# POOL's gathers of a pass released in five groups of 6, 7, 6, 7 and 6 instead of eight groups of 4

## The chip, the cores and the metric

One core of a Trainium2 chip runs the whole kernel. The metric is the device time of one execution in microseconds (us), the median over three runs; lower is better.

## What is computed

A batch of 2048 samples goes through the top of a recommendation model. For every sample 26 table rows of 128 floats are looked up, stacked with the dense vector to 27 vectors, all pairs of them are multiplied (upper triangle), and three dense layers follow:

```python
combined = jnp.concatenate([dense_output[:, None, :], embeddings], axis=1)   # (2048, 27, 128)
interactions = jnp.einsum('bfd,bgd->bfg', combined, combined)
z = concatenate([dense_output, interactions[:, iu, ju]])                     # iu, ju: triu, k=1
h = jnp.concatenate([z, r_dense_output], axis=1)
h = jnp.maximum(h @ W_top1 + b_top1, 0.0)
h = jnp.maximum(h @ W_top2 + b_top2, 0.0)
y = h @ W_top3
```

## The kernel before, in words

The batch is cut into 16 tiles of 128 samples, and two tiles make a pass: eight passes, numbered b = 0 to 7 here as in the code. The two tiles of a pass are called i = 0 and i = 1.

The lookups go two ways. Ten small tables lie in SBUF, split in a high and a low part, and TensorE (PE) looks their rows up by one-hot matrices that VectorE (DVE) makes (L516): these are ten "units" of 16 matmuls (20 for the last; `unit`, L642 to L653), each in two halves, and every half ends with an increment of `onehot_used`. The other 16 tables are gathered from HBM by POOL: `gather` (L301 to L307) issues one indirect DMA of 128 rows for each table, 16 slots for a tile and so 32 gathers in a pass. Slots 4g to 4g+3 of tile i count up the semaphore `gathered[i][g]`; PE waits for it before the four transposes of that quarter (`transposes`, L655 to L662), and ScalarE (ACT) copies these from PSUM.

PE's program for one pass is written out by hand (L768 to L804). In order: unit 0; the transposes of quarters 0 and 1 of tile 0; units 1 and 2; those of quarters 2 and 3; turns of the pass before (L688); unit 3; turns; unit 4; the second layer of two passes ago (L759); unit 5; `turn_pairs`; units 6 and 7; the transposes of quarters 0 and 1 of tile 1; unit 8; those of quarters 2 and 3; half of the first layer (L724); unit 9; the other half; and at the end the **gram stage**, `gram_products` (L664 to L678): for each of two tiles and two halves, products of one sample each with 26 columns (512 matmul instructions with 512 weight loads in a pass). Each quarter of the gram stage ends with an increment of `gram_ready`.

POOL's program is a loop over the passes 1 to 6 (L344 to L348), with pass 0 and pass 7 written out beside it. In pass b it gathers tile 1 of the same pass first and then tile 0 of the next one, each as four groups of four. Ahead of every group `released` (L312 to L325) waits for a point of PE's work; group (i, g) below is group g of tile i:

- (1, 0): the third of the four gram quarters of the pass before, and the ids of the tile (L315, L316)
- (1, 1): the end of unit 1; (1, 2): two turns (after the transposes of tile 0); (1, 3): the end of unit 4
- (0, 0): the end of unit 5, and the ids; (0, 1): the end of unit 7; (0, 2): all transposes of the pass; (0, 3): the end of unit 9

A slot may be overwritten as soon as its transposes are done. Those of tile 1 are done by the third quarter of the pass before's gram stage, and those of tile 0 in the first quarter of the pass. SyncE (SP) waits for all gathers of a tile before it loads the next ids into the same place (L271 to L273, L282 to L284). `gather_begun` is counted up at each wait and read by nobody.

Of the kernel before, what the change touches and what calls it, by code (L numbers as in the profile page):

```python
# [27 lines left out]
GATHERED = [t for t in range(TABLES) if t not in ONEHOT_TABLES]  # L28
ONE, GATH = len(ONEHOT_TABLES), len(GATHERED)
# [5 lines left out]
HALVES = 2  # L35
HALF = [c // HALVES for c in CHUNKS]
ONEHOT_BUFFERS = 4
UNIT_HALVES = HALVES * ONE


GROUP = 4
GROUPS = [range(s, s + GROUP) for s in range(0, GATH, GROUP)]
assert GATH % GROUP == 0
NG = len(GROUPS)
FIRST_ONEHOT = 1 + GATH
# [15 lines left out]
NT = len(TURNS)  # L61
# [29 lines left out]
def build(nc, dense_t, ids, ids_t, tables, w1, w2, b2, w3, y):  # L91
# [7 lines left out]
    with ctx:  # L99
        def sb(name, shape, dt=f32):  # L100
            return ctx.enter_context(nc.sbuf_tensor(name, shape, dt))

        def sem(name):
            return ctx.enter_context(nc.semaphore(name))

        emb = sb("emb", [P, 2, GATH, D])
        emb_t = sb("emb_t", [P, 2, P, SPAN])
        ids_sb = sb("ids_sb", [P, 2, TABLES], i32)
# [44 lines left out]
        oh_ps = [ctx.enter_context(nc.psum_tensor(f"oh_ps{k}", [P, 2, PAIR], f32)) for k in range(2)]  # L153
        tr_ps = [ctx.enter_context(nc.psum_tensor(f"tr_ps{k}", [P, GROUP, P], f32)) for k in range(2)]
        h2_last = oh_ps[0][:, :, :].rearrange("p a n -> p (a n)")
# [6 lines left out]
        gathered = [[sem(f"gathered{i}_{g}") for g in range(NG)] for i in range(2)]  # L162
# [20 lines left out]
        onehot_used = sem("onehot_used")  # L183
# [6 lines left out]
        turned = sem("turned")  # L190
# [16 lines left out]
        gather_begun, turn_begun = sem("gather_begun"), sem("turn_begun")  # L207

        LAST = STEPS - 1
# [14 lines left out]
        def _(sp):  # L224
            def load_ids(tile, i):
                sp.dma_start(ids_sb[:, i:i + 1, :], ids_v[:, bass.ds(tile, 1), :]).then_inc(ids_ready[i], 16)
# [14 lines left out]
            for u in range(ONE):  # L241
# [3 lines left out]
                if u + 1 == ONE:  # L245
                    for g in range(NG):
                        sp.wait_ge(gathered[0][g], 16 * GROUP)
                    load_ids(2, 0)
# [18 lines left out]
            def next_loads(b):  # L267
# [3 lines left out]
                for g in range(NG):  # L271
                    sp.wait_ge(gathered[1][g], b * (16 * GROUP))
                load_ids(b * 2 + 1, 1)  # L273
# [4 lines left out]
            with sp.Fori(1, LAST) as b:  # L278
# [3 lines left out]
                for g in range(NG):  # L282
                    sp.wait_ge(gathered[0][g], b * (16 * GROUP) + 16 * GROUP)
                load_ids(b * 2 + 2, 0)  # L284
# [6 lines left out]
        @block.gpsimd  # L291
        def _(pool):
            pool.memset(ident[:, :], 0.0).then_inc(zeroed, 1)
            pool.memset(zero[:, :], 0.0).then_inc(consts_made, 1)
            for c in row_i:
                pool.iota(row_i[c][:, :], pattern=[[1, c]], base=0, channel_multiplier=c).then_inc(consts_made, 1)
            pool.wait_ge(zeroed, 1)
            pool.affine_select(out=ident[:, :], in_=ident[:, :], compare_op=ALU.not_equal, fill=1.0, base=0,
                               pattern=[[-1, P]], channel_multiplier=1).then_inc(consts_made, 1)

            def gather(i, g):  # L301
                for s in GROUPS[g]:
                    t = GATHERED[s]
                    pool.indirect_dma_start(  # L304
                        emb[:, i, s, :], None, tables[t],
                        bass.IndirectOffsetOnAxis(ap=ids_sb[:, i, t:t + 1], axis=0),
                    ).then_inc(gathered[i][g], 16)  # L307

            def after_unit(b, u):
                pool.wait_ge(onehot_used, b * UNIT_HALVES + HALVES * (u + 1))  # L310

            def released(b, g, i):  # L312

                if (i, g) == (1, 0):
                    pool.wait_ge(gram_ready, b * 4 - 1)  # L315
                    pool.wait_ge(ids_ready[1], b * 16 + 16)  # L316
                elif (i, g) == (1, 2):
                    pool.wait_ge(turned, b * NT + (2 - NT))
                elif (i, g) == (0, 2):
                    pool.wait_ge(transposed, b * (2 * NG) + 2 * NG)  # L320
                else:
                    after_unit(b, {(1, 1): 1, (1, 3): 4, (0, 0): 5, (0, 1): 7, (0, 3): 9}[i, g])
                if (i, g) == (0, 0):
                    pool.wait_ge(ids_ready[0], b * 16 + 32)
                pool.sem_inc(gather_begun, 1)  # L325

            pool.wait_ge(ids_ready[0], 16)
            for g in range(NG):
                gather(0, g)
            pool.wait_ge(ids_ready[1], 16)  # L330
            for g in range(NG):
                if g == 0:
                    pool.wait_ge(lo_made, OWN_HOMES)
                    pool.sem_inc(gather_begun, 1)
                gather(1, g)
            pool.wait_ge(ids_ready[0], 32)
            for g in range(NG):
                if g == 2:
                    pool.wait_ge(transposed, 2 * NG)
                else:  # L340
                    after_unit(0, {0: 7, 1: 8, 3: 9}[g])
                pool.sem_inc(gather_begun, 1)
                gather(0, g)
            with pool.Fori(1, LAST) as b:  # L344
                for i in (1, 0):
                    for g in range(NG):
                        released(b, g, i)
                        gather(i, g)  # L348
            for g in range(NG):
                released(LAST, g, 1)  # L350
                gather(1, g)


        @block.scalar
# [284 lines left out]
        def _(pe):  # L639
# [15 lines left out]
            def transposes(b, i, g):  # L655
                pe.wait_ge(gathered[i][g], b * (16 * GROUP) + 16 * GROUP)
                n = i * NG + g
                if g > 1:
                    pe.wait_ge(slots_moved, b * (2 * NG) + (n - 1 + AHEAD))
                for k, s in enumerate(GROUPS[g]):  # L660
                    t = pe.transpose(tr_ps[g % 2][:, k, :], emb[:, i, s, :], ident[:, :])  # L661
# [198 lines left out]
```

## Time and profile before

| | |
|---|---|
| median of three runs | 393.64 us (393.28 to 394.01) |
| the profiled execution | 392.23 us, its span 390.4 us |
| mean granted clock of TensorE, as a share of full | 0.973 |
| PE busy | 345.7 us, 89% of the span |
| DVE busy | 244.0 us, 62% |
| ACT busy | 148.3 us, 38% |
| POOL busy | 248.6 us, 64% |
| DMA, mean over the span | 92 GB/s |

How to read it: times inside the execution count from the first instruction of the span. A busy PE in this view is not a PE at its peak, since a matmul's record reaches over the next ones. The share of a whole span mixes stages that have different limits, so the rows below are of single stages.

### The profile page before, as it was taken

Reading aid. Unit: us, or ns where it says so; the run is one execution under the profiler, and the core shown is the slowest. Engines: PE = TensorE matmul, PEld = TensorE weight load, DVE = VectorE, ACT = ScalarE, POOL = GpSimd, SP = SyncE. Lnnn points to the kernel's source line nnn. Section 1 sums busy time; section 2 is a strip of 40 time slices with the busy share of each in tenths; the row PEclk is TensorE's granted clock in tenths of the full one; section 3 lists DMA queues with packets and bytes.
Section 4 is the critical chain, followed back from the end, with each engine's and each line's share of the span. In section 5 each row is a group of like instructions: output and inputs, shape, how many; then the busy total and the mean of one; then the engine's idle time right before and its main releaser. Section 6 shows DMA issues by size and latency. Waiting matters only on the chain.

```text
span 390.4 us, 15159 instructions
## 1 busy us (share of the span) xinstructions
PE 345.7 (89%) x6472; PEld 329.1 (84%) x6472; DVE 244.0 (62%) x306; ACT 148.3 (38%) x303; POOL 248.6 (64%) x265
## 2 busy tenths in 40 slices
PE   0466835799999999999999999999999999999995
PEld 0466824699979998999989998999989998999995
DVE  4769817189266784659367766479366846677133
ACT  2445522263335342433335233524235224534321
POOL 5757778757775777577766776677756776670000
PEclk9989869699999999999999999999999999999999
DMA  7986882324332332333332332332332332120000
GB/s 174 239 172 181 232 295 64 79 65 104 83 94 69 81 82 79 84 96 86 82 89 70 78 109 67 79 90 81 82 88 69 91 99 56 45 54 7 0 2 1
DMA packets 20607, 36.05 MB, mean 92 GB/s; under 512 B 7698, under 2 KB 9490, under 8 KB 20596
## 3 DMA queue, kind: packets, MB, share of 16 engines
q1 hardware_dynamic: 12260, 18.84, 17.7%
q0 software_dynamic: 8192, 16.79, 17.7%
q10 hardware_dynamic: 144, 0.26, 0.5%
q8 instruction: 7, 0.11, 0.1%
q14 instruction: 4, 0.03, 0.0%
HBM read 35.87 MB, written 0.01 MB: 92 GB/s over the span
## 4 chain that ended last, share of the span: by engine, by line
PE 82%; DMA 6%; issue 4%; POOL 3%; DVE 3%; ACT 2%; SPq 0%; DVEq 0%
PE oh_ps L650 39%; PE work_ps L676 13%; PE work_ps L724 10%; PE tr_ps L661 7%; PE work_ps L759 5%; DMA emb<-table,ids_sb 4%; PE work_ps L688 3%; POOL emb L304 3%; PE work_ps L705 1%; DVE onehot L516 1%; DMA gram<-table 1%; PE work_ps L697 1%; PE oh_ps L759 1%; DMA ids_sb<-ids 1%; PE work_ps L701 1%
## 5 line engine op out<-in xcount | busy, mean ns | idle before, releaser
L304 POOL DMA_INDIRECT emb<-table,ids_sb x256 | 247.7, 968 | 102.1 <-issue 74.0
L516 DVE TENSOR_TENSOR onehot<-ids_b,rows_ps 125x1024 fp32r<-125x1024 int32 (+1 forms) x160 | 190.6, 1241 | 30.8 <-PE oh_ps L650 25.6
L650 PE MATMUL oh_ps<-onehot,hi 125*128 125x256 f32 x656 | 172.9, 300 | 18.7 <-DVE lo L529 13.0
L650 PE MATMUL oh_ps<-onehot,lo 125*128 125x256 f32 x656 | 165.6, 288 | 0.0
L650 PEld LDWEIGHTS oh_ps<-onehot,hi 125*128 125x128 f32 x656 | 129.1, 197 | 24.5 <-issue 19.8
L650 PEld LDWEIGHTS oh_ps<-onehot,lo 125*128 125x128 f32 x656 | 129.5, 197 | 0.0
L368 ACT ACTIVATE emb_t<-oh_ps 128x256 f32<-128x256 f32 x80 | 51.1, 641 | 107.4 <-PE oh_ps L650 105.8
L676 PE MATMUL work_ps<-emb_t 128*32 128x26 f32 x4096 | 52.2, 196 | 9.6 <-issue 5.9
L676 PEld LDWEIGHTS work_ps<-emb_t 128*32 128x32 f32 x4096 | 45.2, 110 | 16.8 <-issue 12.1
L384 ACT ACTIVATE emb_t<-tr_ps 128x512 f32<-128x512 f32 x64 | 43.3, 744 | 8.9 <-PE tr_ps L661 8.9
L661 PE MATMUL tr_ps<-ident,emb 128*128 128x128 f32 x256 | 34.8, 278 | 12.1 <-DMA emb<-table,ids_sb 12.1
L661 PEld LDWEIGHTS tr_ps<-ident,emb 128*128 128x128 f32 x256 | 29.4, 143 | 13.2 <-issue 8.3
L556 DVE SCALAR_TENSOR_TENSOR top_in<-work_ps,top_in 128x512 fp32r<-128x512 f32 x14 | 9.6, 689 | 48.1 <-ACT top_in L411 48.1
L724 PE MATMUL work_ps<-top_in,w_hi 128*128 128x256 f32 x168 | 33.4, 282 | 0.0
L389 ACT ACTIVATE gram<-work_ps 128x416 f32<-128x416 f32 x32 | 16.6, 518 | 44.0 <-PE work_ps L676 44.0
L724 PEld LDWEIGHTS work_ps<-top_in,w_hi 128*128 128x128 f32 x168 | 27.3, 189 | 0.0
L411 ACT ACTIVATE top_in<-work_ps 128x512 fp32r<-128x512 f32 x14 | 8.4, 597 | 42.2 <-PE work_ps L724 42.2
L724 PE MATMUL work_ps<-top_in,w_lo 128*128 128x256 f32 x84 | 23.6, 281 | 0.0
L759 PE MATMUL work_ps<-w_hi,top_in 128*128 128x256 f32 x112 | 21.3, 283 | 0.7 <-DVE top_in L556 0.7
L540 DVE COPY pairs<-work_ps 128x40 f32<-128x40 f32 (+4 forms) x40 | 6.6, 216 | 19.9 <-PE work_ps L688 19.9
L759 PEld LDWEIGHTS work_ps<-w_hi,top_in 128*128 128x128 f32 x112 | 17.9, 190 | 0.9 <-DVE top_in L556 0.9
L724 PEld LDWEIGHTS work_ps<-top_in,w_lo 128*128 128x128 f32 x84 | 16.0, 190 | 0.0
(77 smaller groups left out, 230.3 us busy)
## 6 DMA issues: line engine op xcount, KB each, us to landing
ids_b<-ids_t SPq DMA_DIRECT2D x39, 256.0 KB, 3.4
emb<-table,ids_sb POOLq DMA_INDIRECT x256
emb_t<-table SPq DMA_DIRECT2D x3, 448.0 KB
dense_sb<-dense_t SPq DMA_DIRECT2D x8, 128.0 KB
emb<-table SPq DMA_DIRECT2D x2, 448.0 KB
gram<-table SPq DMA_DIRECT2D x2, 448.0 KB
pairs<-table SPq DMA_DIRECT2D x2, 448.0 KB
gram<-w SPq DMA_DIRECT2D x1, 768.0 KB, 5.8
```

The costliest lines, as they stand in the source:

```text
L304: pool.indirect_dma_start(emb[:, i, s, :], None, tables[t], bass.IndirectOffsetOnAxis(ap=ids_sb[:, i, t:t + 1], axis=0),).then_inc(gathere ...
L368: act.activation(emb_t[:, :, :, FIRST_ONEHOT + u], oh_ps[u % 2][:, 0, :].rearrange("d (t p) -> d t p", t=2), ACT.Copy)\
L384: act.activation(emb_t[:, i, :, 1 + GROUP * g:1 + GROUP * (g + 1)], tr_ps[g % 2][:, :, :].rearrange("d f p -> d p f"), ACT.Copy).then_inc( ...
L389: act.activation(gram[:, :, i, u * HALF_QUADS:(u + 1) * HALF_QUADS], work_ps[GRAM_BANK[i][u]].rearrange("r (q g) -> r g q", g=SPAN)[:, 0:S ...
L516: dve.tensor_tensor(onehot[:, n % ONEHOT_BUFFERS, 0:h, :], ids_b[0:CHUNK_ROWS, u, :].unsqueeze(1).to_broadcast([CHUNK_ROWS, h, PAIR]), row ...
L556: dve.scalar_tensor_tensor(lo_part, (h1_last[f] if last else work_ps[H1_BANK[f]]).rearrange("p (a n) -> p a n", a=2), 0.0, hi_part.bitcast ...
L650: mm = pe.matmul(oh_ps[u % 2][:, 0, :], part[:, CHUNK_BASE[u] + chunk, :], onehot[:, (HALVES * u + s) % ONEHOT_BUFFERS, c, :], start=chunk ...
L661: t = pe.transpose(tr_ps[g % 2][:, k, :], emb[:, i, s, :], ident[:, :])
L676: mm = pe.matmul(work_ps[GRAM_BANK[i][u]][j * SPAN:(j + 1) * SPAN, q * SPAN:q * SPAN + SIDE], emb_t[:, i, sample, :], emb_t[:, i, sample, ...
L688: t = pe.transpose(work_ps[TURN_BANK[n]][:, k * P:(k + 1) * P], gram[:, 2 * m:2 * m + 2, :, :].rearrange("f a t q -> f (a t q)"), ident[:, :])
L724: mm = pe.matmul(h1_out(n), w1_sb[w][:, k, n * P:(n + 1) * P], dense_in[:, x, :] if k == 3 else pairs_in[x][:, k, :], start=(k, n, w, x) = ...
L759: mm = pe.matmul((h2_last if last else work_ps[H2_BANK])[:, t * H2:(t + 1) * H2], h1_in[x][k][:, t * P:(t + 1) * P], w2_sb[w][:, k, :], st ...
```

## The change

The groups no longer follow the quarters of a tile. `gather` now issues one slot, and a pass is cut before slots (1, 0), (1, 6), (1, 13), (0, 3) and (0, 10), with a wait ahead of each: the gram quarter as before, the end of unit 2, the end of unit 4, the middle of unit 7, and all transposes. The group from (1, 13) runs over the border from tile 1 to tile 0; there only the wait for the ids stands ahead of (0, 0). The order of the 32 gathers, and what each counts up, stay. In pass 0, where the next tile 0 is gathered, four waits become two: the end of unit 7 and all transposes.

```diff
+PARTS = [(1, 0), (1, 6), (1, 13), (0, 3), (0, 10)]
...
-            def gather(i, g):
-                for s in GROUPS[g]:
...
-                    ).then_inc(gathered[i][g], 16)
+            def gather(i, s):
+                t = GATHERED[s]
...
+                ).then_inc(gathered[i][s // GROUP], 16)
...
-                if (i, g) == (1, 0):
+                if (i, s) == (1, 0):
                     pool.wait_ge(gram_ready, b * 4 - 1)
                     pool.wait_ge(ids_ready[1], b * 16 + 16)
-                elif (i, g) == (1, 2):
-                    pool.wait_ge(turned, b * NT + (2 - NT))
-                elif (i, g) == (0, 2):
+                elif (i, s) == (1, 6):
+                    halves_used(b, HALVES * 3)
+                elif (i, s) == (1, 13):
+                    halves_used(b, HALVES * 5)
+                elif (i, s) == (0, 3):
+                    halves_used(b, HALVES * 7 + 1)
+                elif (i, s) == (0, 10):
                     pool.wait_ge(transposed, b * (2 * NG) + 2 * NG)
-                else:
-                    after_unit(b, {(1, 1): 1, (1, 3): 4, (0, 0): 5, (0, 1): 7, (0, 3): 9}[i, g])
-                if (i, g) == (0, 0):
+                if (i, s) == (0, 0):
                     pool.wait_ge(ids_ready[0], b * 16 + 32)
-                pool.sem_inc(gather_begun, 1)
+                if (i, s) in PARTS or s == 0:
+                    pool.sem_inc(gather_begun, 1)
...
-            for g in range(NG):
-                if g == 2:
+            for s in range(GATH):
+                if s == 0:
+                    halves_used(0, HALVES * 8)
+                if s == 6:
                     pool.wait_ge(transposed, 2 * NG)
-                else:
-                    after_unit(0, {0: 7, 1: 8, 3: 9}[g])
...
             with pool.Fori(1, LAST) as b:
                 for i in (1, 0):
-                    for g in range(NG):
-                        released(b, g, i)
-                        gather(i, g)
+                    for s in range(GATH):
+                        released(b, i, s)
+                        gather(i, s)
```

## Rows read from the trace of the kernel before

**Rows 1.** The page: the chain that ended last, and POOL's group of instructions.

```profile
PE 82%; DMA 6%; issue 4%; POOL 3%; DVE 3%; ACT 2%; SPq 0%; DVEq 0%
...
L304 POOL DMA_INDIRECT emb<-table,ids_sb x256 | 247.7, 968 | 102.1 <-issue 74.0
```

**Rows 2.** Windows by stage: passes 5, 7 up to gram, gram stages of 5, 7, 1.

```profile
core 0: us, PE busy (x) PEld busy (x) DVE busy (x) ACT busy (x) POOL busy (x), PEclk, DMA share, GB/s
245.10:280.90 35.80, 35.78 (x305) 34.76 (x309) 22.96 (x31) 14.04 (x31) 25.80 (x29) 1.00 0.33 85
280.90:288.00 7.10, 6.42 (x513) 5.52 (x513) 5.39 (x6) 2.46 (x5) 4.43 (x5) 1.00 0.29 75
330.80:366.60 35.80, 35.75 (x301) 34.71 (x305) 22.90 (x30) 14.06 (x31) 14.38 (x16) 1.00 0.11 29
366.60:371.20 4.60, 4.60 (x514) 4.54 (x513) 1.02 (x2) 2.46 (x5) 0.00 (x0) 1.00 0.00 0
108.20:116.50 8.30, 7.45 (x513) 6.11 (x512) 5.47 (x7) 2.46 (x5) 6.17 (x8) 1.00 0.37 88
```

**Rows 3.** Short windows inside gram stages; the 0.10 us ones count PE's L676 alone.

```profile
284.60:285.30 0.70, 0.57 (x33) 0.38 (x27) 0.70 (x2) 0.00 (x0) 0.70 (x1) 1.00 0.28 83
285.60:286.00 0.40, 0.40 (x70) 0.40 (x62) 0.40 (x1) 0.25 (x1) 0.00 (x0) 1.00 0.67 164
...
281.40:281.50 0.10, 0.10 (x9) 1.00 0.17 41
...
285.10:285.20 0.10, 0.04 (x5) 1.00 0.77 246
...
153.10:153.20 0.10, 0.09 (x7) 1.00 0.00 0
```

**Rows 4.** The chain that ended last: first pieces of gram stages 1, 2, 5, 7, next units.

```profile
108.27 0.89 PE work_ps L676 x55
...
116.52 0.50 PE oh_ps L650 x2
...
152.24 0.88 PE work_ps L676 x62
...
159.37 0.73 PE oh_ps L650 x4
...
280.89 1.27 PE work_ps L676 x74
...
288.00 1.09 PE oh_ps L650 x7
...
366.62 4.58 PE work_ps L676 x329
```

**Rows 5.** Timeline of POOL: slots (1, 4) and (0, 15) of pass 5, (1, 0) after.

```profile
250.89 0.94 POOL L304 DMA_INDIRECT emb<-table,ids_sb  x1 [1.77 <-PE oh_ps L650]
...
284.59 0.94 POOL L304 DMA_INDIRECT emb<-table,ids_sb  x1 [0.30 <-issue]
...
287.28 0.94 POOL L304 DMA_INDIRECT emb<-table,ids_sb  x1 [1.75 <-PE work_ps L676]
```

**Rows 6.** Timeline of ACT, PE and POOL at the gates of passes 5, 2, 1.

```profile
250.12 0.66 ACT L368 ACTIVATE emb_t<-oh_ps 128x256 f32<-128x256 f32 x1 [1.01 <-PE oh_ps L650]
...
252.04 0.62 ACT L368 ACTIVATE emb_t<-oh_ps 128x256 f32<-128x256 f32 x1 [0.77 <-PE oh_ps L650]
...
267.32 0.28 PE L650 MATMUL oh_ps<-onehot,lo 125*128 125x256 f32 x1
...
121.52 0.66 ACT L368 ACTIVATE emb_t<-oh_ps 128x256 f32<-128x256 f32 x1 [1.02 <-PE oh_ps L650]
...
123.05 0.94 POOL L304 DMA_INDIRECT emb<-table,ids_sb  x1 [2.09 <-PE oh_ps L650]
...
123.44 0.62 ACT L368 ACTIVATE emb_t<-oh_ps 128x256 f32<-128x256 f32 x1 [0.77 <-PE oh_ps L650]
...
82.81 0.64 ACT L368 ACTIVATE emb_t<-oh_ps 128x256 f32<-128x256 f32 x1 [1.38 <-PE oh_ps L650]
...
83.58 0.94 POOL L304 DMA_INDIRECT emb<-table,ids_sb  x1 [0.30 <-issue]
```

More of the change, by code:

```diff
@@ L299, in _ @@
                                pattern=[[-1, P]], channel_multiplier=1).then_inc(consts_made, 1)
-            def gather(i, g):
-                for s in GROUPS[g]:
[L303 to L306, printed above, removed]
-                    ).then_inc(gathered[i][g], 16)
-            def after_unit(b, u):
-                pool.wait_ge(onehot_used, b * UNIT_HALVES + HALVES * (u + 1))
@@ L312, in released, with halves_used @@
-            def released(b, g, i):
-                if (i, g) == (1, 0):
+            def gather(i, s):
+                t = GATHERED[s]
+                pool.indirect_dma_start(
+                    emb[:, i, s, :], None, tables[t],
+                    bass.IndirectOffsetOnAxis(ap=ids_sb[:, i, t:t + 1], axis=0),
+                ).then_inc(gathered[i][s // GROUP], 16)
+            def halves_used(b, n):
+                pool.wait_ge(onehot_used, b * UNIT_HALVES + n)
+            def released(b, i, s):
+                if (i, s) == (1, 0):
@@ L320, in released @@
                     pool.wait_ge(transposed, b * (2 * NG) + 2 * NG)
-                else:
-                    after_unit(b, {(1, 1): 1, (1, 3): 4, (0, 0): 5, (0, 1): 7, (0, 3): 9}[i, g])
-                if (i, g) == (0, 0):
+                if (i, s) == (0, 0):
                     pool.wait_ge(ids_ready[0], b * 16 + 32)
-                pool.sem_inc(gather_begun, 1)
+                if (i, s) in PARTS or s == 0:
+                    pool.sem_inc(gather_begun, 1)
             pool.wait_ge(ids_ready[0], 16)
-            for g in range(NG):
-                gather(0, g)
+            for s in range(GATH):
+                gather(0, s)
@@ L330, in _ @@
             pool.wait_ge(ids_ready[1], 16)
-            for g in range(NG):
-                if g == 0:
+            for s in range(GATH):
+                if s == 0:
                     pool.wait_ge(lo_made, OWN_HOMES)
                     pool.sem_inc(gather_begun, 1)
-                gather(1, g)
+                gather(1, s)
             pool.wait_ge(ids_ready[0], 32)
-            for g in range(NG):
-                if g == 2:
+            for s in range(GATH):
+                if s == 0:
+                    halves_used(0, HALVES * 8)
+                if s == 6:
@@ L339, in _ @@
                     pool.wait_ge(transposed, 2 * NG)
-                else:
-                    after_unit(0, {0: 7, 1: 8, 3: 9}[g])
-                pool.sem_inc(gather_begun, 1)
-                gather(0, g)
+                if s in (0, 6):
+                    pool.sem_inc(gather_begun, 1)
+                gather(0, s)
             with pool.Fori(1, LAST) as b:
                 for i in (1, 0):
-                    for g in range(NG):
-                        released(b, g, i)
-                        gather(i, g)
@@ L349, in _ @@
-            for g in range(NG):
-                released(LAST, g, 1)
-                gather(1, g)
+                    for s in range(GATH):
+                        released(b, i, s)
+                        gather(i, s)
+            for s in range(GATH):
+                released(LAST, 1, s)
+                gather(1, s)
         @block.scalar
```

## The prediction, made before the changed kernel was run

> **What bounds the kernel now.** I began with the chain of work that ended last: PE holds 82% of it, POOL 3% [rows 1]. So PE sets the time, and a gather matters only where it delays PE. Next I asked where PE loses time, with windows cut by stage. From the start of a pass to its gram stage PE needs 35.8 us in pass 5, beside 25.80 us of POOL, and 35.8 us in pass 7, beside 14.38 us [rows 2]: gathers cost nothing there. The gram stage is different. In the chain it lasts 4.58 us in pass 7, where no gather is left, but 288.00 - 280.89 = 7.11 us in pass 5, 159.37 - 152.24 = 7.13 in pass 2, and 116.52 - 108.27 = 8.25 in pass 1 [rows 4]. The granted clock is 1.00 in all of them, so that isn't it. DVE also differs between pass 7 and pass 5 (1.02 against 5.39 us), but pass 1 has the same DVE work as pass 5 (5.47) and is longer, with more POOL (6.17 against 4.43 us) [rows 2].
>
> Short windows settle more of it. While the last gather of pass 5 runs, 33 matmuls come in 0.70 us; just after it, 70 in 0.40 us, with DVE busy throughout and the DMA engines at 0.67 [rows 3]. (A short window also counts matmuls that reach over its edges.) In slices of 0.10 us the full count is about 34, and each gather brings two holes, about 0.15 and 0.6 us after its start. Inside the first three quarters of pass 5's stage I count seven holes, the first with 9 matmuls and the last with 5; in pass 2 eight, two for each of four gathers, the first with 7 [rows 3]. Holes in the first half us or so of a stage hardly show. The bound in play is therefore PE's gram stage, stretched by the gathers that fall into it.
>
> **Why gathers fall into it.** POOL's 28 gathers from slot (1, 4) on run without a pause: from 250.89 to 284.59, or 33.70 / 27 = 1.248 us each [rows 5]. Of that a gather is 0.94 to 0.97, the rest 0.3 of issue (247.7 and 74.0 us over 256) [rows 1]. The stage begins at 280.89 [rows 4], so the last ones land in it. Only two gates make POOL wait in a usual pass: 1.75 us ahead of (1, 0), and 1.77 ahead of (1, 4), on unit 1 [rows 5]. The other six are open when POOL comes to them.
>
> **The change, part by part.**
> The waits that were open (two turns, units 4, 5, 7 and 9, all transposes) cost nothing where they stand, and removing or moving them gives nothing: the 0.3 us of issue is there with and without a gate, and the cover is POOL's own queue, which is late. Without that cover each would cost its wait.
>
> The gate at (1, 4) goes. Slots (1, 4) and (1, 5) start 1.77 - 0.30 = 1.47 us earlier, beside unit 1 and unit 2. Price to PE: from nothing to one gram-like stretch; the nearest row is the 35.8 us that is the same with 29 and with 16 gathers [rows 2], so nothing.
>
> The new gate at (1, 6) is the one that decides. Unit 2's end is seen by ACT at 252.04; after unit 1 POOL started 250.89 - 250.12 = 0.77 us later than ACT [rows 6]. So (1, 6) starts at 252.81. Six gathers ahead of it are through at 249.42 + 2 x 1.248 = 251.92 (249.42 being where (1, 4) could have started), so POOL now waits 0.89 us more than its usual issue, in place of 1.47. From (1, 6) on 26 gathers are queued behind the wait: the last, (0, 15), starts at 252.81 + 25 x 1.248 = 284.01, not 284.59. All are **0.58 us earlier**. The readers of these slots (transposes, SP's ids loads) wait for nothing that comes later than now, and SP's loads move ahead by the same 0.58; the full matmul rate beside DMA traffic [rows 3] says that they cost nothing.
>
> The gate at (0, 3), the middle of unit 7: its last matmul starts at 267.32 and lasts 0.28 [rows 6], so with 0.8 the gate opens at 268.4. POOL is done with (0, 2) at 252.81 + 13 x 1.248 - 0.30 = 268.7. Open, but by 0.3 us only; late by more, it would eat the gain. The gates at (1, 13) and (0, 10) have several us of room.
>
> Pass 1: unit 2's end reaches ACT at 82.81, so (1, 6) starts at 83.58, which is where it starts today [rows 6]: no gain. Pass 0 and the start keep their order: the queue is late at every gate there too. Pass 2: (1, 4) starts at 123.05 today, so (1, 6) at 125.55; new is 123.44 + 0.77 = 124.21, **1.34 us earlier** [rows 6]. The last pass has no gather in its gram stage. So five stages can shorten, those of passes 2 to 6.
>
> What is 0.58 us worth? Two ways. **By rate**: in pass 1 gathers cover the whole stage, and 4.58 us of work take 8.25, so a us of gathers costs 1 - 4.58 / 8.25 = 0.445 us. Passes 3 to 6 gain 0.58 x 0.445 = 0.26 each. Pass 2 gains 0.60, less the gather (1, 0) that then falls into the last quarter as in pass 5, where it starts at 287.28 [rows 5]; that costs 0.30 (below). Sum 4 x 0.26 + 0.30 = 1.3 us. **By holes**: pass 2 lost 7.13 - 4.58 = 2.55 us in eight, 0.32 each; pass 5 lost 2.53, of which seven holes are 2.24 and (1, 0) the other 0.3. After the change gathers start 0.62, 1.87 and 3.12 us into the stage (281.51, 282.76, 284.01), with six holes: 4 x 0.32, and in pass 2 2.55 - (6 x 0.32 + 0.30) = 0.33; sum 1.6 us. The bounds: nothing, if the holes shift within the stage and none leaves it; and 2.8 us, if a whole gather leaves each of five stages at (8.25 - 7.13) / 2 = 0.56 (pass 1 has two more gather starts inside than pass 2). The two counts lie close, so I take 1.45.
>
> The profiled execution took 392.23 us, 1.83 of it around the span; it would take 390.8. The median shown is 1.41 us above that execution, so against it the forecast is 393.64 - 1.45 = **392.2 us**, 0.37% less.
>
> **A rule against it.** The rows say that PE slows while a gather is made (33 matmuls in 0.70 us) [rows 3]. The Trainium skill, page "SBUF — State Buffer", section "SBUF: two separate sides", says that on the engine side only the port pair that VectorE and GpSimd share causes contention, and that PE never waits on anyone. By that rule moving gathers would leave the gram stage alone and the sum would be 0; the trace speaks against it as far as SBUF is the way by which a gather reaches PE, which no row shows.
>
> **The rivals.**
> *No change, 393.6 us.* The stretch of the gram stage belongs to something that sits at the end of each pass whatever the gathers do, or the holes only move inside the stage. For it: pass 7 lacks DVE's work and its gathers alike. Against: pass 1 against pass 5, and the full rate right after the last gather. A milder form, gathers earlier by half as much as I say, ends here too.
> *More, 390.9 us.* A whole gather leaves each of the five stages: 2.8 us. For it: the fourth gather from the end would start at 284.01 - 3 x 1.248 = 280.27, ahead of the stage's 280.89. Against: its holes hardly show today either.
> *Slower, 394.8 us.* The gate at (1, 6) opens late. In pass 2 POOL started 123.05 - 121.52 = 1.53 us after ACT saw unit 1 end, twice the 0.77 of pass 5 [rows 6], and the trace doesn't show why. Unit 2 is a stricter gate, and 26 gathers stand behind it. Up to 0.77 + 0.58 = 1.35 the change still doesn't lose; at about 2 us, one gather slot more than usual, each of passes 3 to 6 ends its gathers 0.65 later, 4 x 0.65 x 0.445 = 1.2 us. Against it: passes 3 to 6 all show the short lag at unit 1.
>
> **How the numbers follow.** About 0.2% (0.79 us) is what a measurement of this kernel tells from no change. Forecast 0.50, more 0.12, no change 0.25, slower 0.13, of which 0.02 stays within 0.2%. Of the forecast's cases a few fall short of 0.79 us; they go with no change and are in its 0.25. So faster 0.62, same 0.27, slower 0.11. The range reaches from the larger gain to just past no change, 390.7 to 393.8, and leaves out the slower end and a little below. Within the faster cases alone it is 390.7 to 392.8.
>
> **What would show it.** Right: in passes 2 to 6 POOL waits once on unit 2, about 1.2 us idle ahead of (1, 6) with 0.30 of issue in it; (0, 15) starts 3.1 us into the gram stage, not 3.7, with three gather starts in it; that stage takes 6.8 us, pass 1's still 8.2, pass 7's 4.6; the rest of a pass stays 35.8. Wrong: a gram stage of 7.1 with earlier gathers (the price is wrong), POOL idle ahead of (0, 3) (the thin gate), or (1, 6) more than 1.3 us after ACT's copy of unit 2.

## The result, and the profile after

The first comparison gave a ratio of 0.9923 to the kernel before, with a 95% interval of 0.9903 to 0.9943: 0.77% less, or 3.0 us, where 0.37% was forecast. The medians over all 42 runs of each kernel were 391.37 us (386.08 to 393.82) and 393.41 us (390.06 to 396.14), 2.0 us apart. The ratio leaves out runs more than 1.5% above their own kernel's fastest, and as the fastest of the changed kernel was a single 386.08, that kept 29 of its 42 runs and 41 of 42 of the kernel before. The means over all 42 runs are 391.14 and 393.48 us, 2.3 us apart. The profiled executions, 390.20 against 392.23 us, also differ by 2.0.

The page still has PE at the head of the chain:

```profile
PE 82%; DMA 6%; POOL 4%; issue 4%; DVE 1%; ACT 1%; SPq 0%; DVEq 0%
```

The windows by stage answer to [rows 2]: pass 5 up to its gram stage, its gram stage, and that of pass 1 (columns as there).

```profile
243.70:279.42 35.72, 35.72 (x304) 34.70 (x308) 22.91 (x31) 14.07 (x31) 26.27 (x29) 1.00 0.33 88
279.42:286.26 6.84, 6.22 (x513) 5.42 (x513) 5.40 (x6) 2.46 (x5) 3.93 (x5) 1.00 0.25 67
108.09:116.31 8.22, 7.31 (x514) 6.03 (x513) 5.40 (x6) 2.46 (x5) 6.09 (x7) 1.00 0.36 90
```

The rest of a pass is nearly as it was (35.72 against 35.8 us). The gram stage of pass 5 is shorter, with less POOL in it (3.93 against 4.43 us) and the same DVE; that of pass 1 stays.

The chain that ended last gives the edges: the starts of passes 2 and 7, and the gram stages of passes 2 and 5 with the units behind them.

```profile
116.31 0.73 PE oh_ps L655 x4
...
152.04 0.77 PE work_ps L681 x55
...
158.61 1.45 PE oh_ps L655 x10
...
279.42 0.80 PE work_ps L681 x57
...
286.26 1.81 PE oh_ps L655 x13
...
328.85 1.22 PE oh_ps L655 x8
```

Of the kernel before, the same view has the starts of passes 5 and 7, beside that of pass 2 in [rows 4]:

```profile
245.12 2.17 PE oh_ps L650 x16
...
330.85 1.21 PE oh_ps L650 x8
```

From the start of pass 2 to that of pass 7 the kernel before takes 330.85 - 116.52 = 214.33 us and the changed one 328.85 - 116.31 = 212.54: **1.79 us less over five passes**. Ahead of pass 2 it is 0.21 us, from pass 7 on nothing (390.4 - 330.85 and 388.4 - 328.85 are both 59.55). The gram stage of pass 5 falls from 7.11 to 6.84 us, that of pass 2 from 7.13 to 6.57. The rest of pass 5 goes from 280.89 - 245.12 = 35.77 to 279.42 - 243.70 = 35.72.

POOL's timeline shows the new gate. The lines are slots (1, 0) and (1, 6) of pass 3, then (1, 6) and (0, 15) of pass 5 and the (1, 0) behind it, which is that of pass 6:

```profile
158.94 0.94 POOL L305 DMA_INDIRECT emb<-table,ids_sb  x1 [2.79 <-PE work_ps L681]
...
166.43 0.94 POOL L305 DMA_INDIRECT emb<-table,ids_sb  x1 [0.30 <-issue]
...
251.39 0.94 POOL L305 DMA_INDIRECT emb<-table,ids_sb  x1 [1.23 <-PE oh_ps L655]
...
282.60 0.94 POOL L305 DMA_INDIRECT emb<-table,ids_sb  x1 [0.30 <-issue]
...
285.54 0.94 POOL L305 DMA_INDIRECT emb<-table,ids_sb  x1 [2.00 <-PE work_ps L681]
```

POOL idles 1.23 us ahead of (1, 6), forecast 1.19, and (0, 15) starts 282.60 - 279.42 = 3.18 us into the gram stage, forecast 3.1, where it was 284.59 - 280.89 = 3.70 [rows 4, 5]. Passes 4 and 6 wait as pass 5 does (1.22 and 1.25 us). Passes 2 and 3 don't: in pass 2 POOL idles 0.73 us ahead of (1, 6), and in pass 3 the usual 0.30, so that the gate is open when POOL comes to it.

### The profile page after: what moved, and what is told of

The parts are those of the page before. It is cut to its first block, busy times and chain, and to the rows that moved or that the text cites. A ratio compares the mean times of both kernels' runs of the same rounds, so it can differ in the third digit from the quotient of the medians.

```text
span 388.4 us, 15126 instructions
## 1 busy us (share of the span) xinstructions
PE 344.5 (89%) x6472; PEld 328.4 (85%) x6472; DVE 243.8 (63%) x306; ACT 148.4 (38%) x303; POOL 248.9 (64%) x265
## 3 DMA queue, kind: packets, MB, share of 16 engines
q1 hardware_dynamic: 12260, 18.84, 18.1%
q0 software_dynamic: 8192, 16.79, 17.6%
## 4 chain that ended last, share of the span: by engine, by line
PE 82%; DMA 6%; POOL 4%; issue 4%; DVE 1%; ACT 1%; SPq 0%; DVEq 0%
PE oh_ps L655 39%; PE work_ps L681 13%; PE work_ps L729 10%; PE tr_ps L666 7%; PE work_ps L764 5%; DMA emb<-table,ids_sb 5%; POOL emb L305 4%; PE work_ps L693 3%; PE work_ps L710 1%; DMA pairs<-table 1%; PE work_ps L702 1%; PE oh_ps L764 1%; PE work_ps L706 1%; PE oh_ps L752 1%; DVE onehot L521 0%
## 5 line engine op out<-in xcount | busy, mean ns | idle before, releaser
L681 PE MATMUL work_ps<-emb_t 128*32 128x26 f32 x4096 | 50.7, 195 | 9.2 <-issue 5.6
L681 PEld LDWEIGHTS work_ps<-emb_t 128*32 128x32 f32 x4096 | 44.1, 110 | 16.0 <-issue 11.9
L666 PE MATMUL tr_ps<-ident,emb 128*128 128x128 f32 x256 | 35.6, 282 | 11.7 <-DMA emb<-table,ids_sb 11.7
L666 PEld LDWEIGHTS tr_ps<-ident,emb 128*128 128x128 f32 x256 | 30.2, 146 | 12.5 <-issue 9.8
```

The source lines that it names most:

```text
L681: mm = pe.matmul(work_ps[GRAM_BANK[i][u]][j * SPAN:(j + 1) * SPAN, q * SPAN:q * SPAN + SIDE], emb_t[:, i, sample, :], emb_t[:, i, sample, ...
```

## The experiments

The theory (A): all the gain comes from the first cut, by the place at which the queue of gathers ends in the gram stage. The rivals: a part of it comes from the other cuts or from the start (B), and the stretch of the gram stage isn't the gathers' at all. Since a run scatters by some us, the first number of each run is the time from the start of pass 2 to that of pass 7, which the chain of its profile gives.

**Only the first cut.** The later waits and those of pass 0 are the old ones:

```diff
-PARTS = [(1, 0), (1, 6), (1, 13), (0, 3), (0, 10)]
+PARTS = [(1, 0), (1, 6), (1, 8), (1, 12), (0, 0), (0, 4), (0, 8), (0, 12)]
...
```

> Of the change, only the first cut: slots (1, 0) to (1, 5) behind the gram quarter and (1, 6) behind the end of unit 2; every later wait of the loop and those of pass 0 are the old ones. Theory A (all of the gain is that 26 gathers stand behind unit 2 where 28 stood behind unit 1, so that the queue ends 0.58 us earlier and less of it falls into the gram stage): start of pass 2 to start of pass 7 takes 212.5 us as in the changed kernel, not 214.3, and the median falls by the same 1.8 to 2 us. Theory B (a part of the gain comes from the waits that went or moved further down the pass, or from the start): less than 1 us of gain here.

The starts of passes 2 and 7 in its chain:

```profile
115.45 2.18 PE oh_ps L655 x16
...
327.98 1.09 PE oh_ps L655 x7
```

That is 212.53 us, the whole gain of the loop. Median 391.86 us, ratio 0.9953 (0.9924 to 0.9983).

**All but the first cut**, in two comparisons (the second below). `HALVES * 2` is the end of unit 1, `HALVES * 3` that of unit 2:

```diff
...
-                elif (i, s) == (1, 6):
-                    halves_used(b, HALVES * 3)
+                elif (i, s) == (1, 4):
+                    halves_used(b, HALVES * 2)
```

> The changed kernel with the old first cut: (1, 4) behind the end of unit 1; the other cuts and pass 0 as changed. Theory A: no gain, 214.3 us from the start of pass 2 to that of pass 7 and a median within 0.8 us of the kernel before. Theory B: at least 1 us of gain is left.

```profile
115.20 2.18 PE oh_ps L655 x16
...
329.54 1.57 PE oh_ps L655 x11
```

The chain's edges give 214.34 us: nothing gained. Median 392.93 us, ratio 1.0056 (1.0020 to 1.0093); the profile shows no loss that would answer to the ratio.

**Only the changed pass 0**, with the old eight groups in the loop:

> The kernel before with the changed pass 0 alone (two waits in place of four ahead of the next tile's gathers); the loop's eight groups are the old ones. Theory A: no gain, the POOL queue is late at those waits anyway; the start of pass 2 stays at 116.5 us within the scatter of the start, about 1 us. Theory B, in the form that the start gained: 1 us or more less.

```profile
117.04 2.06 PE oh_ps L655 x15
...
331.36 1.69 PE oh_ps L655 x12
```

214.32 us for the five passes, and pass 2 starts no earlier than before (117.04 against 116.52). Median 392.81 us, ratio 0.9967 (0.9927 to 1.0006): no gain that the measurement can tell, and none that the trace shows.

**No gate at (1, 6).** The wait on unit 2 is left out:

```diff
...
-                elif (i, s) == (1, 6):
-                    halves_used(b, HALVES * 3)
```

> The changed kernel without the wait ahead of (1, 6): 32 gathers in one run behind the gram quarter. Theory A: the queue ends another 0.9 us earlier (31 x 1.248 = 38.7 us after (1, 0) in place of 39.6), two gather starts are left in the first three quarters of the gram stage, five stages shorten by another 0.3 to 0.4 us each, and the time is 1.5 to 2 us below the changed kernel. Rival C (the pause ahead of unit 2 protects something in units 0 to 2, or the hole count no longer falls): no gain over the changed kernel, or a loss, with the part of a pass ahead of the gram stage longer than 35.8 us.

In the chain, the gram stage of pass 5 and the unit behind it; in POOL's timeline, (0, 15):

```profile
280.62 0.60 PE work_ps L679 x45
...
287.12 0.97 PE oh_ps L653 x6
```

```profile
283.13 0.94 POOL L305 DMA_INDIRECT emb<-table,ids_sb  x1 [0.30 <-issue]
```

(0, 15) starts 2.51 us into the stage, which lasts 6.50 us. Five passes take 211.20 us. Three gathers still start in the stage, not two, but the first does so at its very beginning. The median of six runs was 388.9 us, ratio 0.9859 (0.9817 to 0.9902). I had not counted pass 1: there too the queue ends earlier, and its gram stage takes 7.18 us in place of 8.22. Nothing is lost in units 0 to 2, so the pause at this gate protects nothing that shows. The run again:

> The same kernel as the one without the wait ahead of (1, 6), for a narrower interval: 211.2 us from the start of pass 2 to that of pass 7 again, the median 1.5 to 2.5 us below the changed kernel and 3.5 to 4.5 us below the kernel before.

211.15 us for the five passes, median 388.12 us, ratio 0.9887 (0.9851 to 0.9924). It beats both kernels.

**The gate at the wrong place.** (1, 4) instead of (1, 6), still behind unit 2:

> The changed kernel with the first cut at (1, 4) instead of (1, 6), still behind unit 2: 28 gathers stand behind the later point. Theory A with the price by rate, 0.445 us for each us of gathers inside the gram stage: (0, 15) starts 1.9 us later than in the kernel before, the gram stages of passes 2 to 6 take 7.9 to 8.2 us, five passes 217 to 219 us in place of 214.3, and the time is 3 to 4.5 us above the kernel before. If a gather that falls later in the stage costs less, or POOL's lateness pushes its next start instead: under 2 us above.

```profile
286.12 0.78 PE work_ps L681 x56
...
294.11 1.92 PE oh_ps L655 x14
```

```profile
291.78 0.94 POOL L305 DMA_INDIRECT emb<-table,ids_sb  x1 [0.30 <-issue]
```

(0, 15) starts 5.66 us into the stage, and that lasts 7.99 us by the chain's edges. Five passes take 218.31 us, 3.98 more than before. The median was 398.78 us, ratio 1.0162 (1.0113 to 1.0210), 6.4 us and over the expected 3 to 4.5. In the profile the excess lies ahead of pass 2, which starts at 119.49 us: 0.3 us of it is the longer gram stage of pass 1 (8.55 us), and whether the remainder belongs to this kernel or to the scatter of the start isn't shown. So a cut with two gathers fewer ahead of the same wait turns the gain into a loss.

**No gathers in the gram stage.** Slots 12 to 15 of tile 0 are left out from pass 1 on, so PE works on old rows there and the result is not that of the model:

```diff
...
-                        gather(i, s)
+                        if i or s < 12:
+                            gather(i, s)
...
```

> The changed kernel without the gathers of slots 12 to 15 of tile 0 from pass 1 on (PE then reuses the rows of the first tile there, and the last eighth of the lookups is left out); DVE's, ACT's and PE's work stay. Theory A (gathers stretch the gram stage): the last gather ends ahead of the gram stage, which takes about 4.9 us in passes 2 to 6 (4.58 and 0.3 for slot (1, 0)), and a pass about 40.6 us; five passes 203 us, the kernel 9 to 10 us below the changed one. Rival (the stretch belongs to DVE's or ACT's work at the end of a pass): the gram stage stays at 6.8 us.

The window over the gram stage of pass 5:

```profile
272.10:277.13 5.03, 4.82 (x513) 4.61 (x513) 5.03 (x6) 2.46 (x5) 0.64 (x1) 1.00 0.09 25
```

DVE is busy in all 5.03 us of the stage and ACT as long as ever, and yet it is 1.8 us shorter. Only (1, 0) is left of POOL, and it accounts for 5.03 - 4.59 = 0.44 us over pass 7's stage here. The rival that blames DVE's or ACT's work falls. Median 378.98 us.

**Plain transfers in place of the four gathers**, from SP's queue. They bring table rows 0 to 127 in order, so the kernel leaves out the ids of these slots:

```diff
...
+                sp.wait_ge(gram_ready, b * 4 - 3)
+                for s in range(12, 16):
+                    sp.dma_start(emb[:, 0, s, :], tables[GATHERED[s]][0:P, :]).then_inc(plain, 16)
...
```

> As the one before, but the four slots left out by POOL are filled by SP with plain DMAs of 128 rows each, the same bytes, issued after the first quarter of the gram stage (table rows 0 to 127, so the ids of these slots are left out). If POOL's making of the gather slows PE: gram stage about 4.9 us as without them, 5.1 at most. If the traffic into SBUF does it: about 0.56 us for each of the four, 6.5 to 7.2 us.

SP's four issues in its timeline, and windows over the gram stage and over the issues:

```profile
274.49 1.77 SPq L278 DMA_DIRECT2D emb<-table  x4
```

```profile
273.23:278.28 5.05, 4.81 (x512) 4.60 (x513) 5.05 (x6) 2.46 (x5) 0.66 (x1) 1.00 0.31 78
274.60:276.60 2.00, 2.00 (x249) 2.00 (x238) 2.00 (x4) 0.93 (x2) 0.00 (x0) 1.00 0.25 71
```

The stage takes 5.05 us, as without the transfers, and PE has no idle time in the window over the issues. So it is POOL's making of a gather that slows PE, not the bytes that land. The plain transfers also lie in another kind of queue (on the page, hardware_dynamic rises from 12260 packets in the changed kernel to 16292, and the gathers' software_dynamic falls from 8192 to 7296); POOL's own work and what its descriptors cause elsewhere are not told apart. Median 380.32 us.

**(1, 0) behind the whole gram stage**, on top of the kernel without the gate at (1, 6):

```diff
...
-                    pool.wait_ge(gram_ready, b * 4 - 1)
+                    pool.wait_ge(gram_ready, b * 4)
```

> The kernel without the wait ahead of (1, 6), and with (1, 0) behind the end of the whole gram stage in place of its third quarter. (1, 0) then no longer falls into the last quarter (worth 0.44 us by the stage of 5.03 against 4.59), but the queue starts about 1.1 us later and ends as much later. By rate (0.445 us for each us of gathers in the stage, wherever it lies): 1.1 x 0.445 = 0.5 lost, 0.44 gained, no change to 211.2 us for five passes, within 0.5. If the place counts (a gather in the last quarter is dearer or cheaper than one in the first): a difference of 1 us or more over five passes.

```profile
278.98 1.26 PE work_ps L679 x74
...
285.80 1.21 PE oh_ps L653 x8
```

```profile
282.66 0.94 POOL L305 DMA_INDIRECT emb<-table,ids_sb  x1 [0.30 <-issue]
```

The no-change branch of the expectation falls: five passes take 213.11 us, 1.9 more. (0, 15) starts 3.68 us into a stage of 6.82 us. The kernel before had it at 3.70 in a stage of 7.11 [rows 4, 5], so the gather in the last quarter costs 0.29 us, not 0.44. And 3.68 - 2.51 = 1.17 us later cost 6.82 + 0.29 - 6.50 = 0.61 us, 0.52 for each us, more than the 0.445 that I used. So the queue's delay cost more and the gather in the last quarter less than the expectation had them. Much the same, 0.27 us, shows inside the changed kernel: its pass 2, without a gather in the last quarter, has a stage of 6.57 us, and pass 5, with one, 6.84, with (0, 15) at 3.16 and 3.18 us. Median 390.7 us, ratio 0.9965 (0.9933 to 0.9997).

**The changed kernel again, and all but the first cut again.**

> The changed kernel once more. Theory A (the loop gives 1.8 us, all else is the scatter of the start): the span from the start of pass 2 to that of pass 7 is 212.5 us again, and the ratio to the kernel before comes out near 1 - 1.8 / 393.4 = 0.9954. Theory B (the change takes about 3 us off, 1.2 of them ahead of pass 2): a ratio near 0.992 again, and a start of pass 2 clearly below 116 us.

```profile
118.97 1.09 PE oh_ps L655 x7
...
331.52 1.57 PE oh_ps L655 x11
```

> The changed kernel with the old first cut (1, 4) behind unit 1, once more: it has the changed pass 0 and the changed later cuts. Theory A: 214.3 us for the five passes, and no measurable gain over the kernel before (under 0.8 us). Theory B: 1 us or more below the kernel before, from the start.

The chains give 212.55 us for the changed kernel and 214.29 us for the other (in its first run 214.34). The ratio of the changed kernel, 0.9923 in the first comparison, was 0.9999 (0.9969 to 1.0029) here, although the loop gives the same 1.8 us. Neither theory's ratio came: 0.9954 and 0.992 both lie outside the interval, so the ratios of single comparisons don't settle 1.8 us. The medians were 391.72 and 392.99 us. The other kernel had 1.0006 (0.9974 to 1.0039). The start of pass 2 in this profile, 118.97 us, isn't below 116, so the theory that the start gained falls.

| kernel | (0, 15) into the gram stage of pass 5 | that stage | passes 2 to 6 |
|---|---|---|---|
| no gate at (1, 6) | 2.51 us | 6.50 us | 211.20 us |
| changed | 3.18 | 6.84 | 212.54 |
| before | 3.70 | 7.11 | 214.33 |
| (1, 4) behind unit 2 | 5.66 | 7.99 | 218.31 |

A us by which the queue ends later costs 0.51, 0.52 and 0.45 us from line to line in pass 5. Passes 4 and 6, with shifts of 0.51 and 0.55 us from the kernel before to the changed one, gained 0.23 us each, which is 0.45 and 0.42: the price is about half, and no closer known.

## Why the prediction was right, and where it was wrong

**The bound and the mechanism** held. PE is slowed in the gram stage, by gathers and not by DVE's work (the stage without them: 5.03 us), and the rest of a pass stays between 35.7 and 35.8 us whatever POOL does. Of the cuts only the first does anything. The gate at (0, 3) was open, as worked out, and pass 1 gained nothing (8.22 us).

**The times of the queue** held in passes 4 to 6: in pass 5 (0, 15) starts 38.90 us after the pass in place of 39.47, 0.57 earlier against 0.58 (0.52 within the stage, which itself starts 0.05 earlier), and the idle time is 1.23 against 1.19 us. Pass 2 held too: (1, 6) starts at 124.01, forecast 124.21 with a pass that started 0.21 later. In pass 3 the forecast wait on unit 2 did not come; (0, 15) gained 0.49 us there, as the old wait at (1, 4), 0.43 us beyond the usual issue in that pass, was gone.

**The size was wrong in the sum of the five stages.** It was put at 1.45 us and measured 1.79. Two of its terms failed: that of pass 2 (0.30 to 0.33 us put, 0.56 measured) and that of the rest of a pass (nothing put, 0.18 us measured). Passes 3 to 6, from start to start, gained 0.39, 0.27, 0.32 and 0.26 us, 0.31 on average. Of this their gram stages gave 0.27 on average (0.33, 0.23, 0.27, 0.23): the count by rate (0.26) had that, with some luck, as in pass 5 a smaller shift (0.52 us) met a higher price (0.52). The count by holes (0.32) met the total and not the stage. The other 0.04 to 0.05 us a pass, 0.18 in the four, lies ahead of the gram stage, where the forecast put nothing: 35.77 us became 35.72. In passes 3 to 6 the three other runs with the old first gate have 35.77 to 35.79 us there, and the two other runs with the new one 35.72 to 35.75; the cause stays open. The larger miss is pass 2: 0.30 to 0.33 us was forecast, by taking off the gather (1, 0) "that then falls into the last quarter as in pass 5". It didn't: its stage gained 7.13 - 6.57 = 0.56 us. ACT took the third quarter at 157.32, and (1, 0) started at 158.94, behind the end of the stage, 1.62 us later; in the kernel before it was the same 1.62 us, which I could have read there (the lines of ACT first):

```profile
157.32 0.52 ACT L394 ACTIVATE gram<-work_ps 128x416 f32<-128x416 f32 x1 [0.61 <-PE work_ps L681]
```

```profile
158.09 0.52 ACT L389 ACTIVATE gram<-work_ps 128x416 f32<-128x416 f32 x1 [1.19 <-PE work_ps L676]
...
159.71 0.94 POOL L304 DMA_INDIRECT emb<-table,ids_sb  x1 [2.01 <-PE work_ps L676]
```

**The rest of the measured 3.0 us, some 1.2, is not in the loop.** About 0.7 us of it is the distance from the ratio to the plain means of the same runs (2.3 us). No profile shows the remainder as a gain: the start of pass 2 lies between 115.20 and 119.49 us in the kernels above that make all gathers, with no order by the change to pass 0, while the five passes of one kernel agree within 0.05 us. The same kernel gave 0.9923 and 0.9999 in two comparisons. The mean over all runs of both is 391.3 us (54 runs), and that of the kernel before in the same two comparisons 393.2 us (71 runs): 1.9 us less, close to the loop's 1.8. So my sentence that 0.2% is what a measurement can tell was wrong too: the start alone scatters by more. What makes the start scatter wasn't tried.

**The rivals.** No change and slower did not come; the price of the slower one is confirmed by the late gate (0.45 us for each us). A whole gather leaving each stage would have been 0.56 us in each; only pass 2 came to that, by its larger shift ((0, 15) 1.35 us earlier within the stage) and the late (1, 0). The first ratio (3.0 us) lies near this rival's 2.8, but by its own mechanism the loop would have to give 2.8, and it gave 1.79.

**The rule.** The Trainium skill, "SBUF — State Buffer", section "SBUF: two separate sides", keeps engine ports and DMA ports apart; the plain transfers, which cost PE nothing (5.05 against 5.03 us), agree. Its sentence that PE never waits on anyone is about ports; taken as a rule for the time of this stage, as the forecast's "rule against it" did, it gives 0 us, and 1.79 came: each us of gathers on POOL costs PE about half a us. By which way POOL reaches PE (SBUF, the queue of PE's instructions or another) no run here shows.

## What to carry to other kernels

An engine that is off the critical path can still cost the bound engine time by when it works: look at the same stage with and without it, and price the overlap by the us. With a queue that runs late, a gate is priced by how many instructions stand behind it and when it opens; gates that are open on arrival are free, and the one that closes last decides, here so much that dropping it was worth more than moving it. Read a change of a few us from two edges inside the trace when the start scatters by as much.

## What was not expected of the hardware

The holes in PE's gram stage come with POOL's making of a gather, and transfers of the same bytes from SP make none (5.05 us with 256 KB landing). At the first gate of pass 3 POOL starts 1.62 us after ACT, in the kernel before, the changed one and the one without the gate at (1, 6) alike; at the same gate of pass 5 it is 0.86 us in the changed kernel. The cause stays open.
